# The meeting of TensorE and VectorE inside the window LSTMs, put one turn later

**Trace summary.** How to read it: one execution, slowest core, us unless ns; L and a number is a source line. 1 busy time by engine, 2 the same in 40 slices (tenths; PEclk the granted TensorE clock), 3 DMA queues, 4 the chain that set the end, 5 groups by cost and what they waited for, 6 DMA issues and landing times. The chain is left out here.

```text
span 1928.7 us, 28159 instructions
## 1 busy us (share of the span) xinstructions
PE 1698.1 (88%) x7147; PEld 1045.3 (54%) x7147; DVE 1296.7 (67%) x5406; ACT 932.6 (48%) x2523; POOL 280.2 (15%) x652
## 2 busy tenths in 40 slices
PE   7999999986557787899866999999999778999998
PEld 3444666642222343222363777777776555666666
DVE  5777665679878878798567898884146463444444
ACT  3884665666323333323222666666666643333332
POOL 1222222210000000000020333333333100000000
PEclk9999997898778888899957999999999886999999
DMA  6000000000000000000100000000000016000000
GB/s 180 1 1 1 2 2 1 1 1 0 0 0 0 1 1 1 0 1 0 44 0 1 1 0 0 0 0 0 0 0 1 1 44 131 12 11 14 19 11 22
DMA packets 22959, 24.43 MB, mean 13 GB/s; under 512 B 1861, under 2 KB 20041, under 8 KB 22089
## 3 DMA queue, kind: packets, MB, share of 16 engines
q1 hardware_dynamic: 22856, 23.34, 4.6%
HBM read 14.95 MB, written 8.39 MB: 12 GB/s over the span
## 5 line engine op out<-in xcount | busy, mean ns | idle before, releaser
L1343 PE MATMUL psum<-wide,Wih 128*128 128x512 f32 (+1 forms) x504 | 325.1, 762 | 90.8 <-DVE win_o L1399 55.0
L1618 PEld LDWEIGHTS psum<-Whh,hT 128*128 128x128 f32 x2048 | 248.4, 192 | 61.7 <-issue 55.8
L1618 PE MATMUL psum<-Whh,hT 128*128 128x128 f32 x2048 | 249.3, 275 | 0.0
L1601 PE MATMUL psum<-wide,Wih 128*128 (+1 forms) x516 | 242.7, 593 | 1.1 <-PEq L1525 1.1
L1343 PEld LDWEIGHTS psum<-wide,Wih 128*128 128x128 f32 x504 | 104.0, 211 | 221.4 <-issue 102.1
L1649 ACT ACTIVATE scaled<-psum,weight 128x128 f32<-128x128 f32 x512 | 145.9, 369 | 125.9 <-PE psum L1618 125.9
L249 PE MATMUL psum<-tab 128*128 128x512 f32 x320 | 181.5, 654 | 0.0
L1670 POOL TENSOR_TENSOR total<-total,scaled 128x512 f32<-128x512 f32 x112 | 142.6, 1273 | 244.6 <-ACT scaled L1649 244.6
L1635 ACT ACTIVATE hT<-psum,b 128x512 f32<-128x512 f32 x258 | 167.5, 697 | 6.8 <-PE psum L1601 5.8
L1346 PE MATMUL psum<-win_o,Whh 128*128 128x512 f32 (+1 forms) x288 | 137.9, 562 | 0.0
L1346 PEld LDWEIGHTS psum<-win_o,Whh 128*128 128x128 f32 x288 | 61.0, 212 | 117.3 <-issue 117.3
(11 more groups left out here) (540 smaller groups left out, 3077.7 us busy)
## 6 DMA issues: line engine op xcount, KB each, us to landing
aside<-x SPq DMA_DIRECT2D x1, 4096.0 KB, 11.8
out<-lstm_RES SPq DMA_DIRECT2D x16, 256.0 KB, 3.4
lstm_RES<-aside SPq DMA_DIRECT2D x2, 1792.0 KB, 18.7
tab<-in_tables SPq DMA_DIRECT2D x1, 1378.5 KB, 5.7
Wih<-in_Wih SPq DMA_DIRECT2D x1, 1024.0 KB, 5.1
Whh<-in_Whh SPq DMA_DIRECT2D x1, 1024.0 KB, 7.2
Wih<-in_W SPq DMA_DIRECT2D x1, 1024.0 KB, 5.9
Whh<-in_W SPq DMA_DIRECT2D x1, 1024.0 KB, 8.0
```

The lines of the kernel that those rows point to most:

```text
L1343: mm = T.matmul(bank[4 * j + gate][:, 0:cols], wih[:, w], at(p, batches, count, i * 2 + j, s), start=True, stop=s == 0)
L1601: T.matmul(bank[2 * (n % 2) + c][:, :], prm["W1"][:, e * HIDDEN + c * N:e * HIDDEN + (c + 1) * N], xnT[:, bass.ds(g, 1), :].rearrange("p a ...
L1618: mm = T.matmul(bank[4 + e % 2][:, at], hT[e % 2][c][:, at], prm["W2"][:, w:w + DIM], start=c == 0, stop=c == 1)
```

**Starting point.**

- median of 3 runs: 1923.24 us
- the profiled execution's own time: 1930.45 us
- its span: 1928.7 us
- window LSTMs beside the eigenvalues: about 408 to 948 us of the span
- PE / DVE / ACT busy over the span: 88% / 67% / 48%
- idle of PE at the meeting (L474 <- DVEq L567): 28.9 us, once
- busy in 515.00 to 541.00 us: PE, DVE, ACT: 0.08, 24.49, 2.98 us
- busy in 541.00 to 575.00 us: PE, DVE, ACT: 23.96, 22.45, 11.45 us
- busy in 700.00 to 800.00 us: PE, DVE, ACT: 74.71, 80.46, 34.35 us
- busy in 920.00 to 948.00 us: PE, DVE, ACT: 25.33, 8.80, 8.42 us

**Reference program.**

```python
# first graph block on x (64, 128, 128), H = 128
h = relu(einsum('ts,bsh->bth', adj, x @ Wg0 + bg0))
h = relu(einsum('ts,bsh->bth', adj, h @ Wg1 + bg1))
for p in range(1, 5):                       # four short LSTMs, each on the last one's result
    nw = T // p
    wins = h[:, :nw * p, :].reshape(B * nw, p, H)
    last = lstm_last(Wih[p-1], Whh[p-1], bih[p-1], bhh[p-1], wins)   # p steps
    h = h.at[:, arange(nw) * p + (p - 1), :].set(last.reshape(B, nw, H))
...
# second graph block needs the eigenvectors of the normalized Laplacian of adj
_, U = eigh(L_norm)
```

**Modification.** The bank-5 products of `locate` come after the products of (2, 2, 0) and no longer after those of (2, 1, 0); the wait of `located_read` stands ahead of (2, 2, 1), j = 1. On VectorE, the LSTM steps that may be emitted ahead of the meeting go up to (2, 2, 0), and those that must be emitted go up to the end of (2, 1, 1). No operation is added or taken out.

```diff
@@ TensorE @@
-                        if (p, i, s, j) == (2, 1, 1, 1):
+                        if (p, i, s, j) == (2, 2, 1, 1):
                             located_read(pe)
...
-                    if (p, i, s) == (2, 1, 0):
+                    if (p, i, s) == (2, 2, 0):
                         locate(pe)
@@ VectorE @@
-        bound = [(2, 1, 1)]
+        bound = [(2, 2, 1)]
...
         def all_before():

-            while due[0][1] < (2, 1, 0):
+            while due[0][1] < (2, 2, 0):
                 serve()
```

**Predicted.** VectorE's fixed order was taken to bound the kernel around the meeting. The removed wait of 7.14 us, some 0.5 us more in smaller waits and perhaps 0.5 us back led to 1916.0 us, range 1912 to 1920.5.

**After the run.** New time over old: 0.9957, so close to no change.

The changed kernel took 1913.34 us (median of 20 runs, 1904.75 to 1927.24), the kernel before 1919.99 us beside it (20 runs, 1915.48 to 1924.72). The ratio is 0.9957, 95% interval [0.9942, 0.9973]: 8.3 us less, with an interval of 5.2 to 11.1 us (the ratio times 1919.99 us); the two medians differ by 6.7 us. The profiled execution took 1913.85 us, its span is 1912.1 us.

The account below looks back on a forecast made before the run.

Parts of the forecast that it names:

- the smaller waits: VectorE's waits around the meeting besides the 7.14 us one: some 0.5 us more gained, perhaps 0.5 us back in the new order.
- the right wait and path: VectorE after the meeting stands 7.14 us for the gates of (2, 1, 1), j = 0; the new order removes this.
- The start of the sum: Time of the kernel before from which the gain was taken: 1923.24 us, a median of three runs.
- most of TensorE's 28.86 us of idle was worth nothing by itself: TensorE at the meeting: it is ahead, waiting 28.86 us for the tally, then 10.04 us for a hidden state; VectorE's idle counts.
- the moved cell work costs the same on either side, and its gates are ready: VectorE's cell work of (2, 1, 1), 2 x 3.4 us, moves ahead of the meeting at equal cost; gates end near 539 us.
- the gain lasts to the end: After the hidden state of (2, 2, 0), 573.18 us before and near 566 us after, every engine keeps the same order.
- The feared loss by slow starts after a longer idle: TensorE idles about 20 us ahead of (2, 2, 1); longer slow starts lose the 7 us and some 4 us more, 1927 us.

**Why the prediction was right in its path and wrong in its size.**

**The main cause.** The change is worth what VectorE no longer waits. Before, VectorE reached the cell work of (2, 1, 1) right after the meeting, while TensorE was allowed to begin those 16 products only at the meeting, so VectorE stood 7.14 us for their gates. With the change the products run while VectorE finishes its tallies, and that wait is gone; the block of LSTMs and eigenvalues fell from 539.8 to 529.8 us. Two runs show that it is this wait and not TensorE's idle. With the meeting left in its old place and only VectorE's cell work of (2, 1, 1) put later, TensorE still idled 28.86 us at the meeting, and the kernel took 1911.42 us against 1918.33 us, its block 530.6 us. With the new place of the meeting but a 5.32 us wait put back on VectorE, the block rose to 535.0 us and the kernel took 1918.89 us, where the changed kernel run beside it took 1912.25 us.

**The step that failed: the smaller waits, put at nothing net.** The prediction named the right wait and path. Its sum was 7.14 us plus "some 0.5 us more in smaller waits, and perhaps 0.5 us back", 7.2 us in all. In the timelines the smaller waits were worth 2.7 us net, and with the 7.14 us that is 9.8 us of the block's 10.0 us. They are four parts:

- 0.82 us is TensorE's speed on the tally products, which the sum left out. Before, they took 1.87 us, from 540.92 to 542.79 us, behind 28.86 us of idle, at a granted clock of 0.50, the level of 1.2 GHz. With the change they took 1.05 us, from 536.65 to 537.70 us, behind 0.40 us of idle, at 1.00, the level of 2.4 GHz.
- 0.72 us is overlap. The release of TensorE went out at 536.6 us, while VectorE's last hidden product ran (536.56 to 537.25 us), so part of TensorE's work passed beside it; before, VectorE had nothing left to run there. Together with the 0.82 us this took the wait from 2.02 to 0.48 us. With the 5.32 us wait put back, TensorE again took 1.87 us at 0.50 and VectorE waited 1.30 us: that is the overlap alone.
- 0.85 us is the wait for the gates of (2, 2, 1), 1.83 us before and 0.98 us after. It follows the length of TensorE's slow start there, which differed between the kernels without following the wait ahead of it (last section), so it isn't shown that this part is the change's.
- 0.3 us is from the waits for a tanh ahead of the hidden products.

The end-to-end measurement, 8.3 us with an interval of 5.2 to 11.1 us, holds 7.2 us and 10.0 us alike, so it alone doesn't show this miss; the block's timelines do, and the two executions of the changed kernel agree within 0.8 us.

**The start of the sum was too high as well.** 1916 us is 1923.24 us, a median of three runs, less 7.2 us. Over 20 and 29 runs the kernel before had medians of 1919.99 and 1918.33 us, so the start was 3.25 us or more too high, and against 1919.99 us the forecast stands for only 4.0 us of gain where the runs gave 8.3 us. Both errors go the same way. That the median of 1913.34 us came within 2.7 us of 1916 us is in part luck: 1919.99 us less the block's 10.0 us would be 1910.0 us, and the runs of the changed kernel spread over 22 us.

**That most of TensorE's 28.86 us of idle was worth nothing by itself: right.** What came of filling it, beside the gates in time, is the 0.82 us of speed above. TensorE got 22 products done earlier and then stood 17.76 us in place of 10.04 us ahead of (2, 2, 1), for the hidden state that VectorE had yet to make. With the six products of (2, 2, 0) put behind the meeting again, the kernel took 1912.22 us and the block was 0.8 and 1.6 us longer than in the two executions of the changed kernel.

**That the moved cell work costs the same on either side, and its gates are ready: right.** It began at 528.16 and 533.77 us without a wait for gates. VectorE ran its instructions in the order in which they were put: while it waited before, nothing behind the wait went ahead. The Trainium skill says so too (DVE: scalar operands, raw-bit mode, write accounting and state across instructions, section Flops that outlive an instruction): the engine's queue is one in-order queue. The trace agrees, with 7.14 us in which not one recurrence step ran though none of them needed the gates.

**That the gain lasts to the end: right.** From the gates of (2, 2, 1) to the end of the block it was 363.8 to 364.7 us in six executions.

**The feared loss by slow starts after a longer idle: it didn't come.** After 17.76 us of idle the first two records took 2.08 us, as after 10.04 us before, and the slow stretch lasted 4.8 us in place of 6.5 us.

**What to carry to other kernels.**

Where one engine serves two streams in a fixed order, look for the instruction that it reaches before its operand is ready, and price the change by that wait first; the idle of the engine that feeds it doesn't give the price: filling 28.86 us of it was worth 0.8 us here beside the wait. Then go through the smaller waits one by one, for they made 2.7 of 9.8 us. Take the time to start from out of many runs, not of three. Such a wait can be taken out from either side: start the producer earlier, as the change did (block 529.8 us), or put the consumer behind work that is ready (530.6 us). Cut a span into stages at the drains before reading two traces against each other: here 9.3 us of a 16.6 us difference lay in a stage that the change doesn't touch.

**What the runs showed of the hardware that was not expected.**

**One kernel, 22 us of spread.** The 20 runs of the changed kernel took 1904.75 to 1927.24 us, and their mean granted clock went from 0.928 in the fastest to 0.911 in the slowest. Over the six profiled executions the stage ahead of the block moved by 16.3 us and the one behind it by 2.8 us. Ahead of the block is where the eigenproblem's chain passes through TensorE and back at every step. These windows are 100 to 200 and 200 to 300 us, first of before (that stage ended at 408.1 us), then of the kernel with the 5.32 us wait put back (391.8 us); the columns are the window, its length, busy time with the number of instructions of PE, PEld, DVE, ACT and POOL, and then the granted clock.

```profile
100.00:200.00 100.00, 95.75 (x326) 49.31 (x326) 72.53 (x451) 62.72 (x234) 26.82 (x125) 0.93 0.00 1
200.00:300.00 100.00, 97.92 (x476) 67.84 (x476) 69.07 (x462) 68.59 (x198) 27.30 (x132) 0.91 0.01 1
```
```profile
100.00:200.00 100.00, 94.94 (x360) 49.99 (x360) 75.35 (x473) 65.28 (x238) 28.75 (x135) 1.00 0.00 1
200.00:300.00 100.00, 97.16 (x508) 66.12 (x507) 72.90 (x493) 73.78 (x213) 29.00 (x141) 1.00 0.01 2
```

The instructions are the same in that stage, TensorE is busy over 94% of each window, and yet the clock was 0.91 and 0.93 in one execution and 1.00 in the other; the latter got 34 and 32 more TensorE records done in a window. The Trainium skill describes this clock (TensorE: Matmul & The Clock Gate, section What's actually happening): 1.2 GHz by default, 2.4 GHz once the engine has been busy, and a count of slow products that differs from run to run of one kernel. The traces agree on the two levels: in the kernel before the granted clock was 0.50 in 515 to 528 us, where TensorE ran nothing, and 1.00 in 546 to 558 us, where it ran without a gap. They also show it at 0.91 over 100 us in which TensorE was busy 98%. What sets the clock back in one execution and not in the other was not tried, and that this spread is the clock's doing rests on the two going together, not on an experiment.

**The length of a slow start varies.** Behind waits for a hidden state, TensorE's pairs of records took about 1.9 us in place of 1.06 us at first; in that stretch of the kernel before (573.9 to 580.4 us) the granted clock was 0.53. Ahead of (2, 2, 1), five kernels show

| kernel | wait ahead of it | slow for | VectorE's wait for its gates |
|---|---|---|---|
| before | 10.04 us | 6.5 us | 1.83 us |
| changed | 17.76 us | 4.8 us | 0.98 us |
| cell work later, meeting not moved | 2.63 us | 3.4 us | 0.46 us |
| changed, the 5.32 us wait put back | 17.76 us | 3.3 us | 0.30 us |
| changed, the six products of (2, 2, 0) behind the meeting | 10.07 us | 4.6 us | 0.75 us |

So the length of the wait doesn't tell that of the slow start, and VectorE's wait for the gates of (2, 2, 1) goes up and down with the latter.

**A release went out while the operation ahead of it still ran.** In VectorE's program the release of TensorE stands behind the last hidden product of (2, 1, 1). It went out at 536.6 us and TensorE began at 536.65 us, while that product ran from 536.56 to 537.25 us; with the 5.32 us wait put back TensorE began at 535.29 us, the product ran from 535.20 to 535.89 us. So where a release must say that the operation ahead of it has finished, its place in the order doesn't do it by itself; here the last tally that TensorE was released to read had been written by 533.74 us.
